# A token mixer: all reciprocal roots taken in one operation, and the rotation of v taken straight from PSUM with a second, permuted projection

## The chip, the cores and the metric

The kernel runs on one core of a Trainium2 chip. The time is device microseconds (us) of one execution, the median over several. A program on one core has five engines that run side by side, each through its own list of instructions in order, and wait for each other with semaphores: PE (TensorE, matmul), DVE (VectorE), ACT (ScalarE), POOL (GpSimd) and SP (SyncE, which here only issues DMAs).

## The reference, cut to what matters

The program is two layers over an input of 8 sequences of 512 tokens of 256 numbers: a state-space mixer and a small mixture of experts (layer 0), then a gated decay mixer and a mixture of eight experts (layer 1). All is float32. The change lies in the mixer of layer 1, whose reference begins so:

```python
xn = _rmsnorm(x, norm_scale)              # x * rsqrt(mean(x*x) + 1e-6), scaled, clipped
xc = conv(xn, conv_w) + conv_b            # 4 taps along the tokens, each channel by itself
xc = xc * sigmoid(xc)
fused = xc @ in_proj_w                    # 256 -> 768
dt_raw, v, gate_raw = split(fused, 3)
# _rope on v, 16 heads of 16 channels, half = 8, cos and sin of token and channel:
v1, v2 = v[..., :half], v[..., half:]
v = concatenate([v1*cos - v2*sin, v1*sin + v2*cos])
v_in = v * dt                             # dt = softplus(dt_raw + dt_bias), clipped
# then: cumulative sums with decay in chunks of 64 tokens, a head mix, the gate,
# an output projection, the residual, a layer norm
```

So the rotated v is v * cos + v' * sin, where v' has the two halves of each head exchanged and the sign of the first half is put into the table of sin.

## The kernel before, in words

`program` runs `layer0`, `layer1_mixer` and `layer1_experts` one after the other. Only `layer1_mixer` is touched. It goes over the 8 sequences in a pipeline of turns. In turn n the front stage works on sequence n, the project stage on n-1, the scan stage on n-2, the output stage on n-3, the routing stage on n-4 and the scatter on n-5, so that turns 0 to 4 fill the pipeline and turns 8 to 12 drain it. In a tile of [128 x 1024], 128 channels lie on the partitions and two blocks of 512 tokens beside each other; a block of 512 tokens fills one PSUM bank.

The order of the work is written out by hand. `STEPS` names the steps of a turn (norm, scan, turn, mix, project, carry, convolve, rotate, out, gate, end, route); `slots` gives every engine its steps in that order, and within a step the stages in the order of that engine's list. An engine never goes on to a later step while it waits in an earlier one.

What matters for the change, by engine:

- POOL, in its order: `norm` of the front stage takes the reciprocal root of 4 mean squares of the sequence (L1341, a power with exponent -0.5); `growing` multiplies the scan's input (L1369); `scatter` issues four indirect DMAs (L1396, L1398); `final` (L1375, L1378); `rotate` multiplies val by cos (L1352) and val_swap by sin (L1353); `norm` of the output stage takes another root and a shift (L1386, L1388); `rotate_sum` adds the two (L1356); `times_dt` multiplies by dt (L1361).
- ACT: `rows_out` copies the transposed rows out of PSUM (L1482); `normed` scales the tokens by the roots (L1414, waits for L1341); the exponentials of the scan (L1457, needs a table load); `first_taps` (L1420); `values` copies the projected v out of PSUM (L1436); softplus (L1442, L1444); silu (L1426); `gates` (L1450); the output's norm (L1472).
- DVE: the decays (L1600, L1603, and six small operations L1608 to L1615); `dt_in` (L1576); `gated` (L1641); `clip` (L1553); `sums` (L1620 to L1632); `choose` of the routing (L1666 to L1681); `swap`, a shuffle of val within the partitions into val_swap (L1584); `other_taps`, the convolution (L1561); `residual` and the moments (L1647, L1509, L1514, L1654, L1655); `place` (L1686 to L1698).
- PE: `mix` (L1789), the projections of dt (L1762), `rows_in` (L1814), `logits_in` (L1824), `norm_in` (L1751), the projections of v (L1762), `out` (L1801), `places_in` (L1831, L1832), the projections of the gate (L1762).

The six projections of a sequence go through two PSUM banks in turn (`proj`): dt0, dt1, v0, v1, gate0, gate1. A projection is two matmuls, and PE opens a bank only when its last content was drained. Matmuls in float32 stand in the trace as two instructions each, so "x8" is two projections. `Banks.open` is the wait of PE, `read` that of the reader, `drain` the release, `taken` a wait for a release.

Of the kernel before, what the change touches and what calls it, by code (L numbers as in the profile page):

```python
# [1127 lines left out]
def layer1_mixer(nc, keep, ctx, dram, arena, consts, xres, blocks, moe_weights, moe_loaded, empty, slots_dram, filled):  # L1128
# [10 lines left out]
    def count(name, per, credit=0):  # L1139
        return Count(sem(name), per, credit)  # L1140
# [8 lines left out]
    cut.take(EARLY * EXPERT_COLS)  # L1149
    w_in = cut.take(KD, 3 * D)  # L1150
    w_out = cut.take(KD, D)
# [14 lines left out]

    cos, sin = spread(table("cos"), 1, KD), spread(table("sin"), 1, KD)
    minus_half = cut.take(TILES)
    spare = cut.take(1)

    ms = cut.take(NT)
    inv = cut.take(NT)
    rstd = cut.take(2, TILES)
    clip_hi, clip_lo = cut.take(KD), cut.take(KD)
# [47 lines left out]
    front = banks("front", 0, [f"xn{k}" for k in range(KD)])  # L1222
    proj = banks("project", 2, [f"{n}{k}" for n in ("dt", "v", "gate") for k in range(KD)])
    outp = banks("output", 4, [f"mix{k}" for k in range(KD)] + [f"out{n}" for n in range(2)])
# [8 lines left out]
    ms_made, bounds_made = sem("mean_squares_made"), sem("bounds_made")  # L1233
    rstd_ready, xr_ready = count("rstd_ready", 1), count("xr_ready", 1)
    clip_ready, tap_ready = count("clipped", KD), count("first_tap_ready", KD)
# [76 lines left out]
    def _(pool):  # L1312
# [10 lines left out]
        pool.wait_ge(setup, 2)  # L1323
        rot_chain = Chain(pool, sem("pool_rotation_steps"), 3)
        final_chain = Chain(pool, sem("pool_final_steps"), 1)
# [8 lines left out]

        def front_stage(s):
            def norm():
                if first(s, 0):
                    pool.wait_ge(ms_made, 4)
                at = s.index * TILES
                given = ms[:, at:at + TILES] if isinstance(at, int) else ms[:, bass.ds(at, TILES)]  # L1340
                nc.gpsimd.tensor_tensor(rstd[:, s.par], given, minus_half, ALU.pow).then_inc(rstd_ready.sem, 1)  # L1341

            return {"norm": norm}
# [38 lines left out]
        def output_stage(s):  # L1382
            def norm():
                shift_chain.begin(s)
                pool.wait_ge(var1_ready.sem, var1_ready.upto(s))
                shift_chain.link(nc.gpsimd.tensor_tensor(rstd1, var1, minus_half, ALU.pow))  # L1386
                shift_chain.end()
# [15 lines left out]

        slots(pool, [(3, output_stage), (2, scan_stage), (1, project_stage), (0, front_stage), (5, scatter_stage)])

    @block.scalar
    def _(act):
        act.wait_ge(vec_ready, 16)

        def front_stage(s):  # L1410
            def normed():
                act.wait_ge(rstd_ready.sem, rstd_ready.upto(s))
                for j in range(TILES):
                    ins = nc.scalar.activation(xr[:, j], token_rows(s, j)[:, 0], ACT.Copy, scale=rstd[:, s.par, j:j + 1])  # L1414
                ins.then_inc(xr_ready.sem, 1)
# [14 lines left out]
        def project_stage(s):  # L1430
            def values():

                act.wait_ge(v_ready.sem, v_ready.upto(s, 0))
                for k in range(KD):
                    ps = proj.read(act, s, f"v{k}")
                    proj.drain(nc.scalar.copy(val[:, k], ps[:]), f"v{k}")  # L1436

            def softplus():
# [12 lines left out]

            return {"project": values, "convolve": softplus, "end": gates}

# [40 lines left out]
    def _(dve):  # L1494
# [76 lines left out]
        def project_stage(s):  # L1571
# [169 lines left out]
    def _(pe):  # L1741
# [16 lines left out]
        def project_stage(s):  # L1758
# [398 lines left out]
def laid_out(i):  # L2157

    def blocks(v):
# [16 lines left out]
                                blocks(i["L1_attn_dt_bias"])], 1),  # L2176
        "w_in1": i["L1_attn_in_proj_w"],
        "mix_rows": np.repeat(np.asarray(i["L1_attn_head_mix"]), L1_HD, 0),
# [25 lines left out]
```

## Time and profile before

| What | us |
|---|---|
| Median of three runs | 1252.2 (1245.93 to 1258.76) |
| Profiled execution, its own time | 1239.27 |
| Span of its instructions | 1237.5 |
| Mixer of layer 1 in it | about 616 to 925 |
| Busy over the span: PE, DVE, ACT, POOL | 1009.3, 815.8, 545.7, 530.0 |
| Mean granted clock of TensorE | 0.886 of full |

The span runs from the first instruction to the last; the profiled execution's own time is 1.8 us longer. It was 1.0% faster than the median of the three runs. Busy times are averages over three stages with different limits, so the mixer is read by itself below, from its timeline. A line of the timeline gives the start in us, the length in us, the engine, the line and operation, output and inputs, the shape, how many were merged, and in brackets how long the engine stood idle before and who released it.

### The profile page before, as it was taken

The page shows a single profiled execution, that of the slowest core. Times are in us where ns is not written, and L with a number is a line of the kernel's source. Part 1 is how long each engine was busy: PE and PEld are TensorE (multiplying, and loading weights), DVE is VectorE, ACT ScalarE, POOL GpSimd, SP SyncE. Part 2 cuts the span into 40 slices and gives each one's busy share as a digit, 9 for nine tenths or more (in the row PEclk, how much of TensorE's full clock was granted, in tenths as well). Part 3 has the DMA queues.
Part 4 walks back from the last instruction along what each step waited for, and adds up shares of the span by engine and source line. Part 5 has one row for each costly group of instructions (what it writes and reads, how often), then busy time and mean ns, then how long its engine had stood idle before and what let it go on. Part 6 is the DMA issues. An engine that isn't in the chain of part 4 may idle for free. (4 is left out here: it accounts for less than half of the span.)

```text
span 1237.5 us, 17686 instructions
## 1 busy us (share of the span) xinstructions
PE 1009.3 (82%) x5184; PEld 790.6 (64%) x5185; DVE 815.8 (66%) x1852; ACT 545.7 (44%) x775; POOL 530.0 (43%) x497
## 2 busy tenths in 40 slices
PE   2788898979898898988457777777637999999996
PEld 2566676758676676766323444444436989999996
DVE  3557687776868687866468888889842445554554
ACT  2544445453553445453154555554214344444441
POOL 2142626263352626354137758888730222222222
PEclk9788998988898898999578888888667999999998
DMA  7100000000000000000070000000025611111110
GB/s 231 23 1 14 1 15 1 6 10 0 14 0 14 1 14 0 5 10 1 3 275 0 1 0 18 17 17 18 30 73 197 219 50 34 34 34 41 33 34 5
DMA packets 31012, 46.16 MB, mean 37 GB/s; under 512 B 4653, under 2 KB 24750, under 8 KB 30704
## 3 DMA queue, kind: packets, MB, share of 16 engines
q1 hardware_dynamic: 21360, 31.47, 8.6%
q0 software_dynamic: 3408, 8.43, 1.8%
q10 hardware_dynamic: 6192, 5.68, 1.8%
q8 instruction: 19, 0.31, 0.1%
q14 instruction: 33, 0.27, 0.1%
HBM read 34.38 MB, written 11.05 MB: 37 GB/s over the span
## 5 line engine op out<-in xcount | busy, mean ns | idle before, releaser
L933 PE MATMUL l_bank<-l_split 128*128 128x512 f32 (+1 forms) x624 | 151.4, 387 | 9.9 <-DVE l_split L789 7.0
L2063 PE MATMUL moe_hidden<-l_buffers,xres 128*128 128x128 f32 x1248 | 150.3, 280 | 0.6 <-ACT xres L1994 0.6
L2063 PEld LDWEIGHTS moe_hidden<-l_buffers,xres 128*128 128x128 f32 x1248 | 147.0, 197 | 1.0 <-ACT xres L1994 1.0
L2072 PE MATMUL moe_out<-l_buffers 128*128 x624 | 141.0, 379 | 0.0
L933 PEld LDWEIGHTS l_bank<-l_split 128*128 128x128 f32 x624 | 112.4, 209 | 40.4 <-issue 16.9
L2072 PEld LDWEIGHTS moe_out<-l_buffers 128*128 128x128 f32 x624 | 115.6, 190 | 14.2
L1762 PE MATMUL l_bank<-l_buffers 128*128 128x512 f32 x192 | 102.2, 683 | 13.5 <-issue 6.2
L742 DVE SCALAR_TENSOR_TENSOR l_buffers<-l_bank,l_buffers 128x511 f32<-128x511 f32 (+2 forms) x120 | 89.0, 748 | 36.0 <-ACT l_buffers L577 33.2
L2000 ACT ACTIVATE l_buffers<-l_buffers 128x1024 f32<-128x1024 f32 x39 | 41.2, 1057 | 159.4 <-DVE l_buffers L2018 159.4
L1964 POOL TENSOR_TENSOR l_buffers<-l_buffers 128x1 f32<-128x1 f32 x39 | 22.2, 569 | 187.3 <-DVE l_buffers L2034 187.3
L506 POOL TENSOR_TENSOR l_buffers<-l_buffers 128x512 f32<-128x512 f32 x32 | 64.6, 2020 | 62.6 <-DVE l_buffers L832 62.3
L1046 PE MATMUL l_bank<-l_buffers 128*128 128x256 f32 x256 | 75.5, 446 | 19.0 <-ACT l_buffers L624 14.8
L1994 ACT COPY xres<-l_buffers 128x2048 f32 x39 | 73.7, 1891 | 18.5 <-issue 17.5
L1762 PEld LDWEIGHTS l_bank<-l_buffers 128*128 128x128 f32 x192 | 41.7, 225 | 62.8 <-issue 54.3
L1046 PEld LDWEIGHTS l_bank<-l_buffers 128*128 128x128 f32 x256 | 53.8, 222 | 42.6 <-DVE l_buffers L821 13.5
L457 POOL TENSOR_TENSOR l_buffers<-l_buffers 128x512 f32<-128x512 f32 x32 | 34.1, 1065 | 105.1 <-ACT l_buffers L552 105.1
L2018 DVE TENSOR_TENSOR l_buffers<-moe_hidden,l_buffers 128x1024 f32<-128x1024 f32 x39 | 47.8, 1225 | 45.0 <-PE moe_hidden L2063 45.0
L1068 PEld LDWEIGHTS l_bank<-l_buffers 128*128 128x128 f32 x512 | 61.3, 196 | 23.6 <-issue 19.7
L1068 PE MATMUL l_bank<-l_buffers 128*128 128x64 f32 x512 | 65.5, 282 | 1.7 <-DVE l_buffers L715 1.3
L577 ACT ACTIVATE l_buffers<-l_bank,l_buffers 128x512 f32<-128x512 f32 x40 | 31.0, 776 | 73.9 <-PE l_bank L933 73.9
L556 ACT ACTIVATE l_buffers<-l_bank 128x512 f32<-128x512 f32 x32 | 19.2, 599 | 99.9 <-PE l_bank L933 99.8
L2026 DVE TENSOR_TENSOR l_buffers<-moe_out,l_buffers 128x256 f32<-128x256 f32 x39 | 16.6, 425 | 67.1 <-PE moe_out L2072 67.1
(263 smaller groups left out, 2201.5 us busy)
## 6 DMA issues: line engine op xcount, KB each, us to landing
l_buffers<-in_w SPq DMA_DIRECT2D x16, 1024.0 KB, 6.4
l_buffers<-slots ACTq DMA_DIRECT2D x39, 129.0 KB, 2.2
xres<-in_x SPq DMA_DIRECT2D x1, 3584.0 KB, 16.8
l_buffers<-in_w_in SPq DMA_DIRECT2D x1, 1160.0 KB, 8.3
l_buffers<-in_tables SPq DMA_DIRECT2D x1, 1032.0 KB, 8.4
l_buffers<-l_buffers SPq DMA_DIRECT2D x8, 128.0 KB, 2.2
l_split<-l_own_hi SPq DMA_DIRECT2D x8, 128.0 KB
l_split<-l_own_lo SPq DMA_DIRECT2D x8, 128.0 KB
```

The lines of the kernel that those rows point to most:

```text
L457: nc.gpsimd.tensor_tensor(x_dt[:, j % 2].rearrange("p (h d) -> p h d", h=HEADS), x, spread(dt[:, s.par, j], 2, HEADDIM), ALU.mult).then_in ...
L506: nc.gpsimd.tensor_tensor(yg[:, j % 2], y[:, j % 2], z[:, j % 2], ALU.mult).then_inc(yg_ready.sem, 1)
L742: ins = nc.vector.scalar_tensor_tensor(out=a[:, back:], in0=ps[:, 0:SEQ - back], scalar=conv_w[:, m, TAPS - 1 - back:TAPS - back], in1=a[: ...
L933: ins = mm(ps, a, b, start=(i == 0), stop=(i + 1 == len(pairs)))
L1046: ins = mm(ps[:, 0:D], yg_t[:, j % 2, k], w_out[:, k], start=(k == 0), stop=(k == INNER // P - 1))
L1068: ins = mm(ps[:, c], mix[:, j % 2, h], x_dt[:, j % 2, c], start=True, stop=True)
L1762: ins = mm(ps[:], w_in[:, k, m * P:(m + 1) * P], xc[:, s.par, k], start=(k == 0), stop=(k == KD - 1))
L1994: nc.scalar.copy(w1_now[:, s.par], weights[:, bass.ds(e * EXPERT_COLS, KD * FF)]).then_inc(w1_ready.sem, 1)
L2000: nc.scalar.activation(h_t[:, s.par], h_t[:, s.par], ACT.Gelu_apprx_tanh).then_inc(gelu_ready.sem, 1)
L2018: nc.vector.tensor_tensor(h_t[:, s.par], hidden_t[s.par][:].rearrange("p (f t) -> p f t", f=FFB), spread(b1[:, bass.ds(e * FFB, FFB)], 2, ...
L2063: ins = mm(hidden_t[s.par][:, f * P:(f + 1) * P], w1_now[:, s.par, k * FF + f * P:k * FF + (f + 1) * P], x_t[:, s.par, k], start=(k == 0), ...
L2072: ins = mm(outs[s.par][:, 0:D], h_t[:, s.par, f], weights[:, bass.ds(e * EXPERT_COLS + (KD * FF + f * D), D)], start=(f == 0), stop=(f == ...
```

## The change

The mean squares of all 32 tiles of 128 tokens are known before the first turn. The changed kernel takes all their reciprocal roots in one POOL operation [128 x 32] ahead of the turns, and POOL's front stage goes; ACT's L1414 waits for it once, in turn 0. The projection matrix gets 256 more columns, a copy of the columns of v with the halves of each head exchanged. PE projects v0, v1, turned0, turned1 in the step where it projected v0, v1, through the same two banks. DVE, in the step where it shuffled, multiplies v0, v1 by cos and turned0, turned1 by sin, from PSUM into val and val_swap (four products of [128 x 512]), waits until the last is drained, and signals POOL. ACT's copies of v, DVE's shuffle and POOL's two products go; POOL keeps the sum, and waits for the signal in its step "gate".

```diff
-    w_in = cut.take(KD, 3 * D)
+    w_in = cut.take(KD, 4 * D)
...
-    proj = banks("project", 2, [f"{n}{k}" for n in ("dt", "v", "gate") for k in range(KD)])
+    proj = banks("project", 2, [f"{n}{k}" for n in ("dt", "v", "turned", "gate") for k in range(KD)])
...                                                                        # POOL
-        def front_stage(s):
-            def norm():
-                if first(s, 0):
-                    pool.wait_ge(ms_made, 4)
-                at = s.index * TILES
-                given = ms[:, at:at + TILES] if isinstance(at, int) else ms[:, bass.ds(at, TILES)]
-                nc.gpsimd.tensor_tensor(rstd[:, s.par], given, minus_half, ALU.pow).then_inc(rstd_ready.sem, 1)
...
+            def rotate_sum():
                 rot_chain.begin(s)
                 pool.wait_ge(swap_ready.sem, swap_ready.upto(s))
-                rot_chain.link(nc.gpsimd.tensor_tensor(val, val, cos, ALU.mult))
-                rot_chain.link(nc.gpsimd.tensor_tensor(val_swap, val_swap, sin, ALU.mult))
-
-            def rotate_sum():
                 rot_chain.link(nc.gpsimd.tensor_tensor(val, val, val_swap, ALU.add))
...
+        pool.wait_ge(ms_made, 4)
+        nc.gpsimd.tensor_tensor(inv, ms, minus_half, ALU.pow).then_inc(rstd_ready, 1)
...                                                                        # ACT
-                act.wait_ge(rstd_ready.sem, rstd_ready.upto(s))
+                if first(s, 0):
+                    act.wait_ge(rstd_ready, 1)
...
-            def values():
-                act.wait_ge(v_ready.sem, v_ready.upto(s, 0))
-                for k in range(KD):
-                    ps = proj.read(act, s, f"v{k}")
-                    proj.drain(nc.scalar.copy(val[:, k], ps[:]), f"v{k}")
...                                                                        # DVE
-            def swap():
+            def rotate():
+                if first(s, 0):
+                    dve.wait_ge(ready, 16 * LOADS)
+                dve.wait_ge(v_ready.sem, v_ready.upto(s, 0))
+                for name, factors, out in (("v", cos, val), ("turned", sin, val_swap)):
+                    for k in range(KD):
+                        ps = proj.read(dve, s, f"{name}{k}")
+                        proj.drain(nc.vector.tensor_tensor(out[:, k], ps[:], factors, ALU.mult), f"{name}{k}")
                 for k in range(KD):
-                    proj.taken(dve, s, f"v{k}")
-                nc.vector.memset(spare, 0.0)
-                nc.vector.stream_shuffle(val_swap.rearrange("p k t -> p (k t)"), val.rearrange("p k t -> p (k t)"),
-                                         [i ^ (L1_HD // 2) for i in range(32)]).then_inc(swap_ready.sem, 1)
-            return {"turn": dt_in, "convolve": swap}
+                    proj.taken(dve, s, f"turned{k}")
+                dve.sem_inc(swap_ready.sem, 1)
+            return {"turn": dt_in, "convolve": rotate}
...                                                                        # PE
             def values_in():
                 project("v0", 2)
                 project("v1", 3)
+                project("turned0", 6)
+                project("turned1", 7)
```

## Rows read from the trace of the kernel before

**Rows 1.** Timeline, POOL: the start of L1369 in turns 2 to 9.
```profile
659.68 2.35 POOL L1369 TENSOR_TENSOR l_buffers<-l_buffers 128x1024 f32<-128x1024 f32 x1 [4.25 <-ACT l_buffers L1457]
...
687.35 2.36 POOL L1369 TENSOR_TENSOR l_buffers<-l_buffers 128x1024 f32<-128x1024 f32 x1 [4.25 <-ACT l_buffers L1457]
...
715.89 2.35 POOL L1369 TENSOR_TENSOR l_buffers<-l_buffers 128x1024 f32<-128x1024 f32 x1 [4.36 <-ACT l_buffers L1457]
...
750.04 2.35 POOL L1369 TENSOR_TENSOR l_buffers<-l_buffers 128x1024 f32<-128x1024 f32 x1 [4.35 <-ACT l_buffers L1457]
...
783.28 2.35 POOL L1369 TENSOR_TENSOR l_buffers<-l_buffers 128x1024 f32<-128x1024 f32 x1 [4.36 <-ACT l_buffers L1457]
...
816.04 2.35 POOL L1369 TENSOR_TENSOR l_buffers<-l_buffers 128x1024 f32<-128x1024 f32 x1 [4.35 <-ACT l_buffers L1457]
...
844.48 2.34 POOL L1369 TENSOR_TENSOR l_buffers<-l_buffers 128x1024 f32<-128x1024 f32 x1 [0.92 <-ACT l_buffers L1457]
...
873.80 2.34 POOL L1369 TENSOR_TENSOR l_buffers<-l_buffers 128x1024 f32<-128x1024 f32 x1 [0.33 <-ACT l_buffers L1457]
```

**Rows 2.** Timeline, POOL within turn 6: a product that goes, and L1388.
```profile
797.08 2.36 POOL L1352 TENSOR_TENSOR l_buffers<-l_buffers 128x1024 f32<-128x1024 f32 x1
...
803.23 1.90 POOL L1388 TENSOR_TENSOR l_buffers<-l_buffers 128x4 f32<-128x4 f32 x1
```

**Rows 3.** Timeline, DVE: turn 6, and the shuffle of turns 4 and 8.
```profile
726.60 1.35 DVE L1584 STREAM_SHUFFLE l_buffers<-l_buffers 128x1024 f32<-128x1024 f32 x1
...
785.67 2.29 DVE L1620 TENSOR_TENSOR_SCAN l_buffers<-l_buffers 128x1024 f32<-128x1024 f32 x1 [1.95 <-POOL l_buffers L1369]
...
790.75 1.34 DVE L1584 STREAM_SHUFFLE l_buffers<-l_buffers 128x1024 f32<-128x1024 f32 x1
...
791.98 4.52 DVE L1561 SCALAR_TENSOR_TENSOR l_buffers<-l_bank,l_buffers 128x511 f32<-128x511 f32 x6
...
799.85 2.04 DVE L1654 TENSOR_SCALAR l_buffers<-l_buffers 128x4 f32<-128x4 f32 x1
...
858.51 1.30 DVE L1584 STREAM_SHUFFLE l_buffers<-l_buffers 128x1024 f32<-128x1024 f32 x1
```

**Rows 4.** Timeline, ACT: L1414 of turns 2 and 3, and the way to L1369 of turn 7.
```profile
655.46 1.71 ACT L1414 ACTIVATE l_buffers<-xres,l_buffers 128x256 f32<-128x256 f32 x4 [6.91 <-POOL l_buffers L1341]
...
683.13 1.71 ACT L1414 ACTIVATE l_buffers<-xres,l_buffers 128x256 f32<-128x256 f32 x4 [10.53 <-POOL l_buffers L1341]
...
807.98 1.07 ACT L1482 COPY l_buffers<-l_bank 128x512 f32<-128x512 f32 x2 [0.75 <-PE l_bank L1814]
...
811.83 1.70 ACT L1414 ACTIVATE l_buffers<-xres,l_buffers 128x256 f32 x4 [2.77 <-POOL l_buffers L1341]
...
814.85 1.06 ACT L1457 ACTIVATE l_buffers<-l_buffers 128x1024 f32<-128x1024 f32 x1
```

**Rows 5.** Instructions of line L1341: length min/median/max in ns.
```profile
L1341 POOL TENSOR_TENSOR l_buffers<-l_buffers x8: 1007/1012/1992, 618.1 to 810.7; 128x4 f32<-128x4 f32 x8
```

**Rows 6.** Timeline, layer 0: a DVE product of PSUM and SBUF.
```profile
607.89 0.69 DVE L904 TENSOR_TENSOR l_buffers<-l_bank,l_buffers 128x512 f32<-128x512 f32 x1 [3.30 <-PE l_bank L1119]
```

**Rows 7.** Timeline, PE: turns 6 and 7.
```profile
786.75 3.62 PE L1801 MATMUL l_bank<-l_buffers 128*128 128x256 f32 x16
...
797.26 5.40 PE L1789 MATMUL l_bank<-l_buffers 128*128 128x512 f32 x8 [2.50 <-POOL l_buffers L1378]
802.49 3.60 PE L1762 MATMUL l_bank<-l_buffers 128*128 128x512 f32 x8
...
829.95 3.70 PE L1789 MATMUL l_bank<-l_buffers 128*128 128x512 f32 x8 [2.26 <-POOL l_buffers L1378]
```

**Rows 8.** Windows of 1 us: busy of PE, PEld, DVE, ACT, POOL, then PEclk.
```profile
798.00:799.00 1.00, 1.00 (x3) 0.48 (x2) 1.00 (x4) 0.14 (x1) 1.00 (x1) 0.50 0.00 0
```

**Rows 9.** The page's costliest groups: the same power on one column.
```profile
L1964 POOL TENSOR_TENSOR l_buffers<-l_buffers 128x1 f32<-128x1 f32 x39 | 22.2, 569 | 187.3 <-DVE l_buffers L2034 187.3
```

**Rows 10.** DMA issues: the load of the mixer's projection matrix.
```profile
l_buffers<-in_w_in SPq DMA_DIRECT2D x1, 768.0 KB, 4.7
```

More of the change, by code:

```diff
@@ L1165, in table @@
         return tables[:, a:a + n]
-    cos, sin = spread(table("cos"), 1, KD), spread(table("sin"), 1, KD)
-    minus_half = cut.take(TILES)
+    cos, sin = table("cos"), table("sin")
+    minus_half = cut.take(NT)
     spare = cut.take(1)
@@ L1172, in layer1_mixer @@
     inv = cut.take(NT)
-    rstd = cut.take(2, TILES)
     clip_hi, clip_lo = cut.take(KD), cut.take(KD)
@@ L1233, in layer1_mixer @@
     ms_made, bounds_made = sem("mean_squares_made"), sem("bounds_made")
-    rstd_ready, xr_ready = count("rstd_ready", 1), count("xr_ready", 1)
+    rstd_ready, xr_ready = sem("rstd_ready"), count("xr_ready", 1)
     clip_ready, tap_ready = count("clipped", KD), count("first_tap_ready", KD)
@@ L1323, in _ @@
         pool.wait_ge(setup, 2)
-        rot_chain = Chain(pool, sem("pool_rotation_steps"), 3)
+        rot_chain = Chain(pool, sem("pool_rotation_steps"), 1)
         final_chain = Chain(pool, sem("pool_final_steps"), 1)
@@ L1333, in mix_weights @@
                                         ALU.mult).then_inc(made, 1)
-        def front_stage(s):
-            def norm():
-                if first(s, 0):
-                    pool.wait_ge(ms_made, 4)
-                at = s.index * TILES
-                given = ms[:, at:at + TILES] if isinstance(at, int) else ms[:, bass.ds(at, TILES)]
-                nc.gpsimd.tensor_tensor(rstd[:, s.par], given, minus_half, ALU.pow).then_inc(rstd_ready.sem, 1)
-            return {"norm": norm}
         def project_stage(s):
@@ L1385, in norm @@
                 pool.wait_ge(var1_ready.sem, var1_ready.upto(s))
-                shift_chain.link(nc.gpsimd.tensor_tensor(rstd1, var1, minus_half, ALU.pow))
+                shift_chain.link(nc.gpsimd.tensor_tensor(rstd1, var1, minus_half[:, 0:TILES], ALU.pow))
                 shift_chain.end()
@@ L1402, in scatter_stage @@
             return {"mix": scatter}
-        slots(pool, [(3, output_stage), (2, scan_stage), (1, project_stage), (0, front_stage), (5, scatter_stage)])
+        pool.wait_ge(ms_made, 4)
+        nc.gpsimd.tensor_tensor(inv, ms, minus_half, ALU.pow).then_inc(rstd_ready, 1)
+        slots(pool, [(3, output_stage), (2, scan_stage), (1, project_stage), (5, scatter_stage)])
     @block.scalar
@@ L1411, in normed @@
             def normed():
-                act.wait_ge(rstd_ready.sem, rstd_ready.upto(s))
+                if first(s, 0):
+                    act.wait_ge(rstd_ready, 1)
                 for j in range(TILES):
-                    ins = nc.scalar.activation(xr[:, j], token_rows(s, j)[:, 0], ACT.Copy, scale=rstd[:, s.par, j:j + 1])
+                    at = s.index * TILES + j
+                    scale = inv[:, at:at + 1] if isinstance(at, int) else inv[:, bass.ds(at, 1)]
+                    ins = nc.scalar.activation(xr[:, j], token_rows(s, j)[:, 0], ACT.Copy, scale=scale)
                 ins.then_inc(xr_ready.sem, 1)
@@ L1450, in gates @@
                     proj.drain(nc.scalar.activation(gate[:, s.par, k], ps[:], ACT.Tanh, scale=0.5), f"gate{k}")
-            return {"project": values, "convolve": softplus, "end": gates}
+            return {"convolve": softplus, "end": gates}
         def scan_stage(s):
@@ L2176, in laid_out @@
                                 blocks(i["L1_attn_dt_bias"])], 1),
-        "w_in1": i["L1_attn_in_proj_w"],
+        "w_in1": np.concatenate([i["L1_attn_in_proj_w"],
+                                 np.asarray(i["L1_attn_in_proj_w"])[:, D + (np.arange(D) ^ (L1_HD // 2))]], 1),
         "mix_rows": np.repeat(np.asarray(i["L1_attn_head_mix"]), L1_HD, 0),
```

## The prediction

> **What bounds the kernel now.** The profile by slices shows three stages; only the second, the mixer of layer 1, is touched, so I read its timeline, engine by engine. I mark a turn by the start of POOL's L1369, since every engine's work hangs on it: from there to the same point a turn later is 32.76 us in turn 6 [rows 1]. The reader should follow one such turn, at t = 0 at 783.28. DVE's L1620 starts at 2.39, the shuffle at 7.47, the taps L1561 at 8.70; L1654, the end of the moments, starts at 16.57 and lasts 2.04 us for four columns, for POOL's second product runs beside it [rows 2, 3]. L1388 on POOL ends at 21.85 [rows 2]. Behind it POOL has the sum, the product with dt and the root L1341, and only then can ACT's L1414 start, after 2.77 us of idling [rows 4]; L1414 (1.70), a table load (1.32 us to the start of L1457) and L1457 (1.06) lead to the next L1369. So the turn is a ring through POOL, DVE, POOL and ACT. PE is in it only for the short transposes ahead of L1482; POOL's list is what ends last. In turn 3 the wait of L1414 for POOL's root is 10.53 us [rows 4].
>
> **What goes.** Two products of 2.36 us [rows 2] and the root of 1.01 us [rows 5] per turn on POOL, the shuffle of 1.34 us on DVE, two copies on ACT. In the ring of turn 6 only these parts count: the stretch of L1654 beyond about 0.2 us (1.8 us), the shuffle (1.3), and the 2.77 us of ACT. The last is not all won: POOL now waits at L1386 with the sum and the dt product behind it, but these are done in about 5.6 us, sooner than ACT's way of 8.2 (2.85 from L1388's end to L1482, then 5.31) [rows 2, 4]. ACT's copies lie beside other work and give nothing, except in turn 1.
>
> **What comes.** Four DVE products: 0.69 us each, the row of PSUM by SBUF [rows 6], bounds 0.6 and 0.8. They have one operand in PSUM, like L1561, whose 4.52 us hold beside a busy POOL, so I give them no stall. Two more projections: a pair takes 3.60 us [rows 7]. By the sum of busy times this is cheap. The order is not. `turned0` uses the bank of v0, and v0 is now drained by DVE in its step "convolve", behind `sums` and `choose`, no longer by ACT as soon as it is projected. So PE stops after v1, at about 3 in the ring, and starts turned0 only when DVE has done its first product: 7.47 + 0.69 + 0.1 = 8.25. Queued behind the waiting projection on PE are L1801, the places, the gates, `mix`, dt and `rows_in`; on DVE, behind the products that wait for turned0 and turned1, the taps, the residual and the moments; on POOL, behind L1386, the sum.
>
> **The clock.** PE would have idled some 5 us there. After 2.50 us of idling the eight instructions of L1789 took 5.40 us, with a granted clock of 0.50 in the stretch (1.2 GHz); after 2.26 us they took 3.70 [rows 7, 8]. So I price a restart at 1.7 us. I charge it to turns 3 to 8, where PE would idle 3.7 us or more, +10.5 us in all; with a clock that held, the sum below would be that much less. The Trainium skill ("TensorE: Matmul & The Clock Gate", section "HAM oscillation — how this bites in real kernels") tells of idle gaps between short groups of matmuls that throw the clock back every time. [...]
>
> **The new ring, turn 6.** PE: 8.25 + 3.60 + 1.7 = 13.55 for turned1; then L1801 3.62, gates 3.60, `mix` 3.70, dt 3.60 [rows 7] give 28.1, the transposes 0.7, and from L1482 the 5.31 us of ACT [rows 4]: 34.1. About 0.6 more (my estimate) for the small matmuls of the places and for DVE, whose gated products and clip now push L1620 back: 34.7. DVE: last product and signal 14.3, then 7.87 from the taps to L1654 and 0.2 for it [rows 3], 3.24 from there to L1388's end, 2.85 and 5.31: 33.8. PE is the later one, by little. Each turn becomes 34.7 us, against 32.76.
>
> **All turns**, the same addition with what each turn lacks or meets (intervals of before from rows 1):
> - To turn 2, -0.9. The power on 128 x 32 is not in the trace: 0.57 us for one column [rows 9], 1.01 for four [rows 5], so 0.148 a column and 5.15 us, bounds 1.0 and 8.1 (eight times the four). ACT starts 4.1 us later, and DVE's first rotation ends 2 us later still; given back: ACT's 6.91 us before L1414 [rows 4] and DVE's and POOL's mutual stalls there.
> - Turn 2, 27.67 to 21.9. No output stage yet. DVE starts the products at 6.3, PE idles only some 2.1 us, so no restart: products and signal 5.1, taps 4.5, the decays 3.9; L1414 no longer waits its 10.53 us for POOL, and L1457 ends at 21.8. -5.8.
> - Turn 3, 28.54 to 33.5. No routing, DVE-bound: 6.85 + 6.85 (products with restart) + 8.1 + 11.7 (L1655 to the next ring). +4.95.
> - Turn 4, 34.15 to 37.25. No scatter, so `choose` meets POOL's `final` as before, and the products start at 10.6, where the shuffle started at 10.71 [rows 3]. PE's chain as in turn 6. +3.1.
> - Turns 5 and 6, 33.24 and 32.76 to 34.7: +1.45 and +1.95.
> - Turn 7, 28.44 to 33.0. Turn 8 has no front, so before, too, L1414 and its wait were absent; only the price is left. +4.55.
> - Turn 8, 29.32 to 29.2. Before, the shuffle came 14.03 us after L1369 [rows 3], because the small decays met POOL's L1369 and `choose` met `final`. DVE would now have them done 0.3 us ahead of L1369, and the products start at 7.8; that pays for them. -0.1.
>
> Sum: -0.9 - 5.8 + 4.95 + 3.1 + 1.45 + 1.95 + 4.55 - 0.1 = +9.2 us. Nothing changes after. The projection matrix loads 1024 KB instead of 768 KB (4.7 us to land [rows 10], so up to 1.6 more); PE needs it after the first silu, itself 4.1 us later, so it costs nothing, and 1.6 us if that cover were gone. The sum stands against the profiled execution: 1239.27 + 9.2 = 1248.5. That execution lay 12.9 us under the median, so for medians I add it to 1252.2: 1261.4.
>
> **Rivals.**
> - Faster: POOL's list was the bound, and what leaves it is won. The two products are 4.7 us on POOL, against 2.8 for four on DVE [rows 2, 6]. If turned0 and turned1 cost DVE no wait, the products with signal last 2.85 instead of 6.85 in six turns and 5.1 in turn 2: 9.2 - 24 - 2.3 = -17, 1235. The Trainium skill ("GPSIMD Engine Reference", section "Engine selection") has two-input elementwise work on VectorE for this reason. For it: POOL's L1341 does release L1414. Against it: the bank order forbids turned0 before DVE's first product. Chance 0.12.
> - Slower: in turn 8 DVE loses its 0.3 us. If L1369 starts before the last small decay, that one waits 2.3 us, `choose` falls behind `final`, and the products start at 14.0 again, +6.2: +15.4, 1267.6. The point is whether L1615 begins before L1369. A clock that stays low over turned1 as well works the same way, +1.7 a turn in six turns, 1271.6. Together 0.35.
> - The change does nothing that can be seen: a held clock, 9.2 - 10.5 = -1.3, 1250.9. This is the lower end of the forecast's own case.
>
> **How the numbers follow.** Forecast, 1261.4, with its own range 1250 to 1266: 0.53. About 1%, 12.5 us, is what can be told from no change. Faster by more: the first rival, 0.12. Slower by more: the second, and the top of the forecast, 0.40. Within: 0.48. The range takes in the low-clock end (1271.6), the long power (+3) and dear products (+2) above, the held clock, a short power (-4) and half of the first rival below: 1241 to 1277.
>
> **What would show it.** Right: PE idle for 4 to 6 us in front of the fifth instruction of the values' projections, released by DVE's new product; L1414 released by L1482's engine order and never by POOL; rings of 34 to 35 us in turns 5 and 6 and of about 22 in turn 2; POOL idle for 8 us before L1386, released by L1655; one power of about 5 us. Wrong: rings near 31 us, or DVE never waiting for the turned banks; then POOL was the bound all along.

## The result: 0.6% slower, and what the profile after shows

The median of the changed kernel is 1261.09 us (1250.3 to 1270.94, 20 runs), beside 1251.09 us (1245.77 to 1259.95, 20 runs) for the kernel before. The ratio is 1.0062, 95% interval [1.0037, 1.0087]; ratios here are of the fast runs alone (for after, the 16 of 20 within 1.5% of its fastest), so they need not be the quotient of the medians. That is slower by less than the 1% that can be told in the sense of the prediction. The profiled execution took 1250.30 us, with a span of 1248.5 us.

The turns are read as in [rows 1], by the start of the product of the scan's input (L1369 before, L1355 after). "Start" is the time from the mixer's first POOL operation to that of turn 2, "end" from that of turn 9 to POOL's last L1396 (L1382 after), the small operation ahead of the mixer's last four indirect DMAs. All times in us:

| | start | 2 | 3 | 4 | 5 | 6 | 7 | 8 | end | mixer |
|---|---|---|---|---|---|---|---|---|---|---|
| before | 42.08 | 27.67 | 28.54 | 34.15 | 33.24 | 32.76 | 28.44 | 29.32 | 44.18 | 300.38 |
| forecast of the changes | -0.9 | -5.8 | +4.95 | +3.1 | +1.45 | +1.95 | +4.55 | -0.1 | 0 | +9.2 |
| after | 40.52 | 21.79 | 31.14 | 37.16 | 33.63 | 34.78 | 32.62 | 27.24 | 46.01 | 304.89 |
| measured change | -1.56 | -5.88 | +2.60 | +3.01 | +0.39 | +2.02 | +4.18 | -2.08 | +1.83 | +4.51 |

So the mixer, the only part that was changed, grew by 4.5 us in this pair of profiles. Layer 0, which was not touched, gave way to it at 627.0 us instead of 617.6, and what follows took 2.9 us less. 4.5 + 9.4 - 2.9 makes the 11.0 us between the two spans: most of that difference is not the change.

What the power ahead of the turns did is best seen in ACT's waits. First, from the view by line of L1414 before, what ACT idled for (us and times):

```profile
  POOL l_buffers L1341: 42.5, 7
```

And the same of L1405, its successor, in the changed kernel:

```profile
  POOL l_buffers L1391: 17.5, 1
```

Seven waits became one, in turn 0, for an operation of 5.43 us. Where the time went instead is in the view by line of the projections (L1751) of the changed kernel. The first part tells what PE idled for, the second who idled for PE:

```profile
its engine sat idle before it (us, times) until:
...
  DVE l_buffers L1571: 53.8, 15
...
who waited for it (us, times):
  DVE l_buffers L1571: 27.9, 18
```

PE and DVE wait for each other over the two banks. The view adds up the idle times of the matmuls and of the weight loads, which run beside each other: 23.8 of the 53.8 us stand before matmuls (7 times), and only these can be set beside DVE's 27.9. Turn 6, from 791.28, is the timeline to compare with [rows 2 to 4, 7] (start, length, engine and line, in brackets the idle time before and its releaser):

```profile
799.71 1.29 DVE L1571 TENSOR_TENSOR l_buffers<-l_bank,l_buffers 128x512 f32<-128x512 f32 x2
800.45 5.40 PE L1751 MATMUL l_bank<-l_buffers 128*128 128x512 f32 x8 [2.50 <-DVE l_buffers L1571]
804.17 0.69 DVE L1571 TENSOR_TENSOR l_buffers<-l_bank,l_buffers 128x512 f32<-128x512 f32 x1 [3.17 <-PE l_bank L1751]
805.89 0.69 DVE L1571 TENSOR_TENSOR l_buffers<-l_bank,l_buffers 128x512 f32<-128x512 f32 x1 [1.03 <-PE l_bank L1751]
...
815.03 1.04 POOL L1372 TENSOR_TENSOR l_buffers<-l_buffers 128x4 f32<-128x4 f32 x1 [10.26 <-DVE l_buffers L1644]
...
816.47 3.60 PE L1751 MATMUL l_bank<-l_buffers 128*128 128x512 f32 x8
818.12 2.08 ACT L1456 ACTIVATE l_buffers<-l_buffers 128x256 f32<-128x256 f32 x4 [4.30 <-POOL l_buffers L1374]
820.25 1.09 PE L1805 MATMUL l_bank<-consts,l_buffers 128*128 128x128 f32 x8 [0.19 <-ACT l_buffers L1456]
...
821.91 1.71 ACT L1405 ACTIVATE l_buffers<-xres,l_buffers 128x256 f32 x4
```

PE idles 2.50 us for the first product, comes back slow (5.40 us for a pair of projections), and DVE waits 3.17 and 1.03 us for the two permuted banks. POOL, which ended last before, now stands idle for 10.26 us. L1405 follows at once behind L1466 and waits for no root. Two chains meet at the transposes L1805: PE's own ends at 816.47 + 3.60 = 820.07, that of DVE, POOL and ACT at 818.12 + 2.08 = 820.20. In turn 5 PE's chain was the later one, by 1.4 us: the transposes there start at 785.47 with no wait, and ACT was through at 784.03.

The other pairs of permuted projections, in turns 2, 3, 4, 5, 7 and 8 (turn 2 merged with the gates behind it):

```profile
674.50 7.15 PE L1751 MATMUL l_bank<-l_buffers 128*128 128x512 f32 x16 [1.70 <-DVE l_buffers L1571]
...
696.23 3.71 PE L1751 MATMUL l_bank<-l_buffers 128*128 128x512 f32 x8 [3.31 <-DVE l_buffers L1571]
...
731.88 5.57 PE L1751 MATMUL l_bank<-l_buffers 128*128 128x512 f32 x8 [7.38 <-DVE l_buffers L1571]
...
766.01 5.40 PE L1751 MATMUL l_bank<-l_buffers 128*128 128x512 f32 x8 [3.98 <-DVE l_buffers L1571]
...
834.42 5.40 PE L1751 MATMUL l_bank<-l_buffers 128*128 128x512 f32 x8 [4.05 <-DVE l_buffers L1571]
...
867.08 3.71 PE L1751 MATMUL l_bank<-l_buffers 128*128 128x512 f32 x8 [0.91 <-DVE l_buffers L1571]
```

Four of the seven were slow (5.4 to 5.6 us), three were not (3.6 to 3.7). Windows of 1 us show the granted clock (the number behind the five engines): full (2.4 GHz) in turn 3, half (1.2 GHz) in turn 6.

```profile
697.00:698.00 1.00, 1.00 (x3) 0.38 (x2) 0.00 (x0) 1.00 (x1) 0.92 (x2) 1.00 0.06 16
...
802.00:803.00 1.00, 1.00 (x2) 0.34 (x1) 0.00 (x0) 0.98 (x2) 0.92 (x2) 0.50 0.00 0
```

### The profile page after: what moved, and what is told of

It reads as the page before. It is cut to its first block and busy times, and to the rows that moved or that the text cites. A ratio compares the mean times of both kernels' runs of the same rounds, so it can differ in the third digit from the quotient of the medians.

```text
span 1248.5 us, 17809 instructions
## 1 busy us (share of the span) xinstructions
PE 1032.0 (83%) x5248; PEld 797.1 (64%) x5249; DVE 805.8 (65%) x1860; ACT 537.6 (43%) x759; POOL 479.7 (38%) x474
## 5 line engine op out<-in xcount | busy, mean ns | idle before, releaser
L1751 PE MATMUL l_bank<-l_buffers 128*128 128x512 f32 x256 | 136.1, 682 | 36.4 <-DVE l_buffers L1571 23.8
L1751 PEld LDWEIGHTS l_bank<-l_buffers 128*128 128x128 f32 x256 | 54.2, 220 | 107.2 <-issue 68.3
L742 DVE SCALAR_TENSOR_TENSOR l_buffers<-l_bank,l_buffers 128x511 f32<-128x511 f32 (+2 forms) x120 | 89.0, 748 | 38.2 <-ACT l_buffers L577 35.4
L1046 PEld LDWEIGHTS l_bank<-l_buffers 128*128 128x128 f32 x256 | 54.8, 225 | 42.9 <-ACT l_buffers L624 13.2
L1068 PEld LDWEIGHTS l_bank<-l_buffers 128*128 128x128 f32 x512 | 62.9, 200 | 24.7 <-issue 20.5
```

The costliest lines, as they stand in the source:

```text
L742: ins = nc.vector.scalar_tensor_tensor(out=a[:, back:], in0=ps[:, 0:SEQ - back], scalar=conv_w[:, m, TAPS - 1 - back:TAPS - back], in1=a[: ...
L1046: ins = mm(ps[:, 0:D], yg_t[:, j % 2, k], w_out[:, k], start=(k == 0), stop=(k == INNER // P - 1))
L1068: ins = mm(ps[:, c], mix[:, j % 2, h], x_dt[:, j % 2, c], start=True, stop=True)
L1751: ins = mm(ps[:], w_in[:, k, m * P:(m + 1) * P], xc[:, s.par, k], start=(k == 0), stop=(k == KD - 1))
```

## The experiments

Each kernel is named by its label. Times and ratios are against the kernel before on the same chip; the table has the profiled mixer of each, as above.

| | start | 2 | 3 | 4 | 5 | 6 | 7 | 8 | end | mixer | ratio |
|---|---|---|---|---|---|---|---|---|---|---|---|
| before_again | 42.15 | 27.67 | 28.61 | 34.15 | 33.24 | 32.77 | 28.45 | 27.06 | 43.48 | 297.58 | |
| after_again | 40.48 | 21.79 | 31.13 | 37.15 | 33.63 | 34.80 | 32.63 | 36.30 | 46.03 | 313.94 | |
| power_alone | 42.22 | 22.86 | 31.75 | 31.19 | 28.69 | 29.25 | 27.41 | 29.28 | 44.18 | 286.83 | 0.9895 |
| rotation_alone | 36.71 | 24.48 | 34.18 | 41.28 | 35.29 | 36.82 | 32.28 | 35.15 | 46.02 | 322.21 | 1.0165 |
| pe_later | 40.59 | 21.80 | 31.11 | 37.01 | 32.72 | 32.32 | 31.19 | 26.61 | 44.35 | 297.70 | 0.9987 |
| both_later | 42.21 | 21.80 | 30.05 | 33.24 | 30.00 | 30.10 | 28.32 | 24.96 | 46.01 | 286.69 | 0.990 |
| after_wait | 40.43 | 21.81 | 31.13 | 37.14 | 33.63 | 34.79 | 32.98 | 28.09 | 43.89 | 303.89 | 1.0051 |
| after_warm | 41.76 | 21.09 | 31.13 | 38.12 | 31.94 | 33.12 | 32.62 | 27.28 | 46.02 | 303.08 | 1.0159 |
| after_warm_again | 42.20 | 23.05 | 31.14 | 37.38 | 33.64 | 33.10 | 33.63 | 35.07 | 47.64 | 316.85 | |
| after_warm_wait | 42.20 | 23.04 | 31.14 | 37.38 | 33.61 | 33.14 | 33.98 | 28.09 | 44.35 | 306.93 | 1.0028 |
| power_split_wait | 38.37 | 23.52 | 28.50 | 31.19 | 28.05 | 29.95 | 27.79 | 28.75 | 43.95 | 280.07 | 0.982 |
| both_split_wait | 38.29 | 22.21 | 31.23 | 33.70 | 30.29 | 31.80 | 28.38 | 27.72 | 43.60 | 287.22 | 0.982 |

My theory was that the change is a gain and a loss: the roots that leave POOL's list give time, and the permuted projection costs more than that, because it stands behind DVE's products in the same step. The rivals: the rotation itself is dear (its matmuls, its DVE time), or the slow clock is.

**The two halves.** power_alone is the kernel before with all roots in one operation:

```diff
-        slots(pool, [(3, output_stage), (2, scan_stage), (1, project_stage), (0, front_stage), (5, scatter_stage)])
+        pool.wait_ge(ms_made, 4)
+        nc.gpsimd.tensor_tensor(inv, ms, minus_half, ALU.pow).then_inc(rstd_ready, 1)
+        slots(pool, [(3, output_stage), (2, scan_stage), (1, project_stage), (5, scatter_stage)])
```

> The kernel before with the one power alone; the rotation as before. Ring theory (POOL's root behind the sum and the dt product held ACT's L1414): the power costs about 4.4 us at the start; turn 2 wins 5 us, turns 3 to 6 win 1.8 to 2.7 us each, so the mixer is about 14 us shorter than before, near 1.1% of the whole. Rival, that POOL's list was not in the ring: 0 to +4 us. Rival, that what changed lies in layer 0 and not in the mixer: no change of the mixer's length.

Measured: 1236.82 us, ratio 0.9895 [0.9863, 0.9926], mixer 13.6 us shorter than before. In turn 6 POOL still has both products (the second is shown), and is through with them 0.24 us before the moments that its next root needs are there:

```profile
806.43 2.35 POOL L1343 TENSOR_TENSOR l_buffers<-l_buffers 128x1024 f32<-128x1024 f32 x1
809.03 1.04 POOL L1376 TENSOR_TENSOR l_buffers<-l_buffers 128x4 f32<-128x4 f32 x1 [0.24 <-DVE l_buffers L1650]
...
814.43 3.22 POOL L1351 TENSOR_TENSOR l_buffers<-l_buffers 128x1024 f32<-128x1024 f32 x1
820.03 2.36 POOL L1359 TENSOR_TENSOR l_buffers<-l_buffers 128x1024 f32<-128x1024 f32 x1 [2.38 <-ACT l_buffers L1452]
```

The turn ends by ACT (L1452), no longer by POOL, whose sum and product with dt are done 2.38 us earlier. One 1 us operation a turn was worth far more than 1 us, because ACT stood behind everything that POOL did ahead of it.

rotation_alone is the other half: the changed kernel with a root per turn on POOL as before.

> The changed kernel with the root of each sequence taken in its turn on POOL again. Ring theory: the start is 4.4 us shorter than in the changed kernel, turns 3 to 6 lose 2 to 3.6 us each because L1414 again waits behind POOL's sum and dt product, so about 7 us more than the changed kernel and 11 to 12 us more than before (+0.9%). Rival, DVE busy time alone (four products for one shuffle, +1.4 us a turn): about equal to before. Rival, POOL's relief counts: 10 us faster than before.

Measured: 1271.64 us, ratio 1.0165 [1.0127, 1.0203], mixer 21.8 us longer than before and 17.3 longer than after, more than expected. Of this, 7.9 us against after are turn 8 alone:

```profile
873.57 2.34 POOL L1366 TENSOR_TENSOR l_buffers<-l_buffers 128x1024 f32<-128x1024 f32 x1 [0.92 <-ACT l_buffers L1447]
...
873.58 2.37 DVE L1610 SCALAR_TENSOR_TENSOR l_buffers<-l_buffers 128x16 f32<-128x16 f32 x1
...
888.27 5.31 PE L1757 MATMUL l_bank<-l_buffers 128*128 128x512 f32 x8 [5.59 <-DVE l_buffers L1577]
```

The rest, 13.9 us over before, is close to what was expected. The two ratios multiply to 0.9895 * 1.0165 = 1.0058, beside 1.0062 for both together: within the intervals the gain and the loss add up. In the profiled mixers the sum is -13.6 + 21.8 = +8.2, beside +4.5 and, in a second profile below, +13.6.

**Which wait costs.** pe_later moves only PE's permuted projections, behind the places:

```diff
                 project("v1", 3)
-                project("turned0", 6)
-                project("turned1", 7)

             def gates_in():
+                project("turned0", 6)
+                project("turned1", 7)
```

> The changed kernel with PE projecting turned0 and turned1 after the output projection and the places, in front of the gates. Ring theory: PE no longer stands still in front of turned0 and the clock holds, but DVE still waits in front of its third product, now for 3.6 us of output projection instead of a low clock; each turn is 0.3 to 1 us shorter than in the changed kernel, the mixer 2 to 5 us. Rival, that PE's queue behind turned0 is the whole loss: 2 to 3 us a turn, 12 to 18 us. Rival, DVE busy time: no change against the changed kernel.

Measured: 1247.86 us, ratio 0.9987 [0.9961, 1.0013], mixer 7.2 us under after (4.8 of it in turns 5 to 7), a little past the upper end and well short of the rival. The view by line of its projections shows why; the first line is what PE idled for, the second who idled for PE:

```profile
  DVE l_buffers L1571: 6.2, 10
...
  DVE l_buffers L1571: 24.3, 18
```

The 53.8 us went down to 6.2 (of the matmuls alone, 23.8 to 2.1), and yet most of the loss stayed, 10.9 us over power_alone: DVE still waits 24.3 us in its own list, with the taps, the residual and the moments queued behind it.

both_later also moves DVE's products of the permuted banks to the next step ("rotate"), behind the taps:

```diff
-            return {"turn": dt_in, "convolve": rotate}
+            return {"turn": dt_in, "convolve": rotate, "rotate": rotate_turned}
```

> As the run with PE's later projection, and DVE does its taps between the products of v and those of turned. Ring theory (the waits of DVE for turned and of PE for v0 are the loss): DVE finds both turned banks filled after its taps, L1655's counterpart comes about 4 us sooner, PE's chain then ends at 31.8 us a turn; 2.5 to 3 us a turn under the changed kernel in six turns, 15 to 19 us in all, and about 1% under the kernel before. Rival, DVE busy time (same operations in another order): no change against the changed kernel. Rival, PE bound: ring stays at 34 us.

Measured: 1237.04 us, ratio 0.990 [0.9867, 0.9932], mixer 18.2 us under after, as expected. Its projections (L1756; the products are L1566), read as above:

```profile
  DVE l_buffers L1566: 32.9, 21
...
  DVE l_buffers L1566: 3.9, 4
```

DVE's wait is what fell from run to run: 27.9 us, 24.3, then 3.9, and the last step took 11.0 us off the mixer while PE's matmuls idled more for DVE than in pe_later (12.7 us of the 32.9, against 2.1). The mixer is level with power_alone (286.69 and 286.83), with the same instructions on PE and DVE as the changed kernel. As a sum, then, the permuted projection and the four products neither cost nor gain here, and the place where they stood is the loss.

By turns it is not level. Turns 4 to 7, the full ones, are 5.1 us longer than in power_alone (121.66 against 116.54; after has 138.19). Turns 2, 3 and 8 are 7.1 us shorter and the end 1.8 longer; 4.3 of the 7.1 are turn 8, whose length is a toss, as the next part shows. Turn 6 of both_later has the reason for the longer turns, with the transposes of power_alone as the last line:

```profile
795.40 3.71 PE L1756 MATMUL l_bank<-l_buffers 128*128 128x512 f32 x8 [1.93 <-DVE l_buffers L1566]
...
803.15 2.08 ACT L1456 ACTIVATE l_buffers<-l_buffers 128x256 f32<-128x256 f32 x4 [3.41 <-POOL l_buffers L1374]
805.83 1.03 PE L1810 MATMUL l_bank<-consts,l_buffers 128*128 128x128 f32 x8
...
814.22 1.09 PE L1809 MATMUL l_bank<-consts,l_buffers 128*128 128x128 f32 x8 [1.69 <-ACT l_buffers L1467]
```

In both_later the transposes follow PE's own list without a wait, 0.6 us behind ACT's 805.23 (and so in turns 3 to 7), so PE is now what ends last, with the longer list and the 1.93 us in it. In power_alone PE waits 1.69 us for ACT. In the full turns the place of the work is thus 16.5 of the 21.7 us by which after is longer than power_alone, and 5.1 us stay.

**Turn 8.** The kernels before and after were profiled once more.

> The kernel before, unchanged, profiled a second time. If the 9.4 us by which layer 0 was longer in the profile of the changed kernel come from run to run: layer 0 again differs by several us from the 617.6 us of the first profile, while the mixer repeats its 300.4 us within 2 us. If layer 0 depends on the kernel: 617 to 619 us again.

> The changed kernel, unchanged, profiled a second time. The mixer took 304.9 us in the first profile. If turn 8 was a coin flip (the last small decay and POOL's L1355 began at the same 858.68): either again 27 us in turn 8, or near 34 to 35 us as in the run with the rotation alone, then about 312 us for the mixer. If it is no coin flip: 304 to 306 us.

The intervals repeat within 0.1 us, except turn 8 (and 0.7 us at the end in before). In before it is 29.32 us in one profile and 27.06 in the other, with the last small decay at 2.38 and 0.18 us. In after it is 27.24 us in one profile and 36.30 in the other. Timeline of the first:

```profile
858.68 2.42 POOL L1355 TENSOR_TENSOR l_buffers<-l_buffers 128x1024 f32<-128x1024 f32 x1 [0.92 <-ACT l_buffers L1441]
...
858.68 0.18 DVE L1604 SCALAR_TENSOR_TENSOR l_buffers<-l_buffers 128x16 f32<-128x16 f32 x1
...
886.13 2.19 DVE L1599 TENSOR_SCALAR l_buffers<-l_buffers 128x16 f32<-128x16 f32 x1
```

And of the second:

```profile
866.48 2.34 POOL L1355 TENSOR_TENSOR l_buffers<-l_buffers 128x1024 f32<-128x1024 f32 x1 [0.91 <-ACT l_buffers L1441]
...
866.49 2.37 DVE L1604 SCALAR_TENSOR_TENSOR l_buffers<-l_buffers 128x16 f32<-128x16 f32 x1
...
875.25 2.47 DVE L1662 TENSOR_TENSOR l_buffers<-l_buffers,consts 128x32 f32<-128x32 f32 x1
...
881.18 6.45 PE L1751 MATMUL l_bank<-l_buffers 128*128 128x512 f32 x8 [6.13 <-DVE l_buffers L1571]
```

DVE's last small decay (128 x 16) starts with POOL's product in one and 0.01 us behind it in the other. Then it lasts 2.37 us instead of 0.18, DVE's routing falls behind `final` on POOL (L1662: 2.47 us), the products come late, PE idles 6.13 us and restarts slowly, 9 us in all. The starts on record do not tell the two cases apart: in after_warm, below, the decay also starts 0.01 us behind POOL's product (859.07 and 859.06), yet lasts 0.18 us, and the product 2.42 instead of 2.34, as in the first profile here. So what decides is not to be seen in these starts. The Trainium skill ("SBUF — State Buffer", section "Who interferes with whom") says that a DVE operation with two inputs in SBUF contends with a GpSimd operation that reads SBUF, and that the order of issue decides which of the two blocks. The lengths agree with it that one of the two is held up, L1604 in one profile and L1355 by 0.08 us in the other; the order of issue itself is not in the trace.

after_wait takes the order out of chance: POOL's product also waits for the last small decay.

```diff
                 pool.wait_ge(grow_ready.sem, grow_ready.upto(s))
+                pool.wait_ge(carry_arg.sem, carry_arg.upto(s))
```

> The changed kernel with one more wait: POOL's L1355 waits until the last small decay of DVE is done. Collision theory: turn 8 is 27 us in every run, the mixer 303 to 306 us, and the median is a few us under that of the changed kernel if some of its runs collide (ratio to before near 1.003). Rival, that no run of the changed kernel collides: the same time as the changed kernel, 1.006, or a little more for the wait.

Measured: 1256.17 us, ratio 1.0051 [1.0020, 1.0083]. By time this tells nothing, as both expected values lie in the interval. By the profile the order is as meant, POOL's L1356 released by the small decay L1605:

```profile
862.73 0.18 DVE L1605 SCALAR_TENSOR_TENSOR l_buffers<-l_buffers 128x16 f32<-128x16 f32 x1
...
863.08 2.36 POOL L1356 TENSOR_TENSOR l_buffers<-l_buffers 128x1024 f32<-128x1024 f32 x1 [1.28 <-DVE l_buffers L1605]
```

Turn 8 is 28.09 us, the end 43.89 instead of 46.01.

**The clock.** after_warm puts two extra matmuls into the gap between v1 and turned0, to see what the slow restart is worth:

```diff
                 project("v1", 3)
+                for _ in range(2):
+                    mm(bank[7][:], w_in[:, 0, 0:P], xc[:, s.par, 0], start=True, stop=True)
                 project("turned0", 6)
```

> The changed kernel with two more matmuls (1.7 us at full clock) into an idle PSUM bank between v1 and turned0, so that PE idles 1.7 us less in front of turned0; their result is not used. Clock theory (a low clock after idling costs 1.7 us a turn): turns 5 to 7 keep the clock and become 1.5 to 1.7 us shorter each, turn 4 not, turn 8 0.8 us longer; mixer about 4 us under the changed kernel. Rival, that the clock is of no matter because DVE's own waits end last: no change or longer.

Measured: 1268.12 us (1251.76 to 1274.19), ratio 1.0159 [1.0111, 1.0206], slower, although its profile has a mixer of 303.08 us, 1.8 under after where 4 were expected. Turns 5, 6 and 7 in it:

```profile
769.75 3.71 PE L1751 MATMUL l_bank<-l_buffers 128*128 128x512 f32 x8 [1.79 <-DVE l_buffers L1571]
...
802.51 3.71 PE L1751 MATMUL l_bank<-l_buffers 128*128 128x512 f32 x8 [1.18 <-DVE l_buffers L1571]
...
834.80 5.40 PE L1751 MATMUL l_bank<-l_buffers 128*128 128x512 f32 x8 [1.89 <-DVE l_buffers L1571]
```

Where the clock held, the turn was 1.7 us shorter (turns 5 and 6): this is the price of a slow pair. But 1.79 us of idling kept it and 1.89 us lost it. The profiled execution was the fastest of six (1251.76), so two more kernels asked what the others did:

> The changed kernel with the two extra matmuls, once more, for a second profile. If the start order in turn 8 is what made its runs slower: turn 8 35 to 37 us instead of 27.3 with the other turns as in its first profile, and a time of 1258 to 1274. Rival: turn 8 stays at 27 to 28 and other turns are longer than in its first profile (turns 5 and 6 at 33.6 and 34.8 again, or layer 0 longer).

> The changed kernel with the two extra matmuls of 128 columns between v1 and turned0, and POOL also waiting for the last small decay. If the extra matmuls made the kernel slower because turn 8 met the later start order in most of its runs, this takes that away: turn 8 28, end 44, mixer about 302, time 1.000 to 1.004 of before. Rival: the extra matmuls themselves cost time in most runs (the clock falls elsewhere in the mixer); then time stays near 1.014 with turn 8 at 28.

The second profile (1261.71 us) has turn 8 in the late order, 35.07 us, but not the other turns of the first: turn 5 is 33.64 again. The last two lines are the first profile's, with the short turn 8 of 27.28 us:

```profile
859.42 2.34 POOL L1355 TENSOR_TENSOR l_buffers<-l_buffers 128x1024 f32<-128x1024 f32 x1 [0.92 <-ACT l_buffers L1441]
...
859.43 2.38 DVE L1604 SCALAR_TENSOR_TENSOR l_buffers<-l_buffers 128x16 f32<-128x16 f32 x1
...
859.06 2.42 POOL L1355 TENSOR_TENSOR l_buffers<-l_buffers 128x1024 f32<-128x1024 f32 x1 [0.92 <-ACT l_buffers L1441]
...
859.07 0.18 DVE L1604 SCALAR_TENSOR_TENSOR l_buffers<-l_buffers 128x16 f32<-128x16 f32 x1
```

With the wait added the time is 1257.13 us, ratio 1.0028 [0.9993, 1.0064], inside the 1.000 to 1.004 expected, with turn 8 at 28.09. Against the second profile turn 8 and the end are 10.3 us shorter, so they can be the larger part of the 16 us or so between the two ratios; how often after_warm's other runs had the late order is not known. Its mixer of 306.93 us, however, missed the expected 302: turn 5 was back at 33.61, and turn 7 was 1.4 us longer than in after. The extra matmuls are no reliable cure for the restart.

**A version that beats both.** power_split_wait is power_alone with the wait of after_wait and the power cut in two, so that turn 0 waits for four columns only:

```diff
-        nc.gpsimd.tensor_tensor(inv, ms, minus_half, ALU.pow).then_inc(rstd_ready, 1)
+        for a, b in ((0, TILES), (TILES, NT)):
+            nc.gpsimd.tensor_tensor(inv[:, a:b], ms[:, a:b], minus_half[:, a:b], ALU.pow).then_inc(rstd_ready, 1)
```

> The kernel before with all roots ahead of the turns, but as two operations (the 4 columns of the first sequence, then the other 28), and with POOL's multiplication of the scan's input also waiting for the last small decay. The one-operation power held the first turn by 5.4 us; four columns took 1.0 us. If that delay and the start order of POOL and DVE in turns 8 and 9 are all that is left in the way: start of the mixer some 4 us shorter than in the run with the power alone (38 instead of 42.2), turns 8 and 9 shorter by 1 to 3 us together, mixer 280 to 283 us against 286.8; time 0.985 of before. Rival: the start is bound by the loads and by DVE's rotation of the first sequence, and the split gives nothing: start 41 to 42, mixer 285 to 287, time 0.989.

Measured: 1231.87 us (1225.06 to 1234.62), ratio 0.982 [0.978, 0.986], mixer 280.07, start 38.37, as expected; against power_alone turn 8 and the end gave 0.8 us together, a little under it, and turn 3 is 3.25 us shorter than in power_alone, which I had not expected. The two powers, merged into one line with the shape of the first:

```profile
630.41 5.78 POOL L1397 TENSOR_TENSOR l_buffers<-l_buffers 128x4 f32<-128x4 f32 x2
```

both_split_wait adds the same two edits to both_later.

> The changed kernel with PE's permuted projections and DVE's products of them in the next step of the turn (as in the run with both later), the power split as in the other run of this kind, and POOL waiting for the last small decay. If the rotation on DVE and PE is worth something once nothing waits for a bank: start 38, turns as with both later, last stretch 44 instead of 46, mixer 280 to 283 us against 286.7, time 0.986 of before and level with the split power alone, so that the second projection has cost and gained nothing. Rival: the start stays at 42, mixer 284 to 287, time 0.99.

Measured: 1238.51 us, ratio 0.982 [0.9763, 0.9877]. The start is 38.29 as expected, but the mixer of its profile is 287.22, not 280 to 283. That profile is of the longest of its six runs (1221.38 to 1241.96 us), so little can be built on it. One part can be read: in turns 5 and 6 PE idles 1.94 us ahead of the gates' projections, and they were slow in one of them.

```profile
775.18 3.71 PE L1759 MATMUL l_bank<-l_buffers 128*128 128x512 f32 x8 [1.94 <-DVE l_buffers L1569]
...
805.34 5.40 PE L1759 MATMUL l_bank<-l_buffers 128*128 128x512 f32 x8 [1.94 <-DVE l_buffers L1569]
```

The cause of the rest (1.2 us in turn 3, 2.8 in turn 8 against both_later) stays open. By time it also stays open whether the permuted projection is better or worse than the shuffle, once placed later: the intervals of the two kernels overlap. The full turns speak against it, with the 5.1 us over power_alone above.

## Why the prediction was right, and where it was not

The time and the sign came as forecast: +10.0 us between the medians against +9.2, the ratio within 1%. Not every step did:

- **The ring through POOL, DVE, POOL and ACT: right.** power_alone shows it directly, with 13.6 us for taking one short operation per turn off POOL's list.
- **The bank order: right, and the core of it.** PE idles in front of the fifth instruction of the values' projections, released by L1571, and POOL idles ahead of L1372 (10.26 us; I said 8). both_later shows that this order is the loss, 18.2 us; in the full turns it is 16.5 of 21.7 us.
- **The products' price: right.** 0.69 us, and no stall beside a busy POOL (1.29 us for two at 799.71, beside POOL's indirect DMAs and L1361; all 32 took 0.678 to 0.693). The Trainium skill ("SBUF — State Buffer", section "Who interferes with whom") has it that a DVE operation with at most one input in SBUF, outside DVE's two-port modes, does not contend with GpSimd; the trace agrees with these 1.29 us.
- **The power: close.** 5.43 us against 5.15; the start was 1.56 us shorter, not 0.9.
- **PE is the later chain, by little: not so in turn 6.** There the two chains ended at 820.07 (PE) and 820.20 (DVE, POOL, ACT); in turn 5 PE was the later, by 1.4 us. The interval, 34.78 against 34.7, hid this, but pe_later did not: with PE's wait gone, DVE's kept most of the loss.
- **The restart: right size, wrong places.** 1.7 us, as after_warm shows, but I charged it to six turns and it came in four (4 to 7). In turn 3 PE idled 3.31 us and the clock held; in turn 8 PE idled only 0.91. The charge in turns 3 and 8 is 3.4 of the 4.7 us by which the mixer's sum was too long. Six restarts at 1.7 us are 10.2 us, not the 10.5 of the prediction, so its held-clock case is -1.0, or 1251.2.
- **Turn 8: a toss, not a number.** The forecast of 29.2 us named the 0.3 us by which the small decays would be ahead of POOL. They start together to 0.01, and the turn is 27.24 or 36.30. The second is my slower rival, priced 35.4; it happened in one of two profiles. I gave it 0.35 with another, and carried the better case in the sum. The 29.32 us of before that I set it against were a toss too: the second profile of before has 27.06.
- **"Nothing changes after": wrong.** The end grew by 1.83 us. Of this 1.4 are the clock again: the output projection there takes 5.11 us, at a granted clock of 0.50 in its first three microseconds, where before, pe_later and after_wait take 3.70 and have ends of 44.18, 44.35 and 43.89. DVE's small decay L1599 at 886.13, beside POOL's L1355, lasts 2.19 us, but that is not enough for it: in pe_later it lasts as long. What makes the clock low there is not shown. The output projection of after:

```profile
910.28 5.11 PE L1792 MATMUL l_bank<-l_buffers 128*128 128x256 f32 x16
```

- **Turn 5** was 1.06 us under: PE restarted 8.36 us into it (766.01 - 757.65), 0.8 earlier than in turn 6, for which I had added 0.6.
- **The total** is thus partly luck. Over the nine intervals +4.5 us was measured where +9.2 was summed, and +13.6 with the second profile (313.94 - 300.38); the medians' +10.0 lies between. Against the second profile of before (297.58) the two are +7.3 and +16.4. That the forecast of 1248.5 us for the profiled execution lies near its 1250.30 is chance: 9.4 us of it are a longer layer 0.
- **The faster rival** (POOL's list was the bound) had a true premise, and power_alone's 0.9895 is its gain. Its condition, that turned0 and turned1 cost DVE no wait, is what failed. Where it nearly holds, in both_later (3.9 us), the time is 0.990 of before.

What I should have done is price the two parts of the change separately. The diff holds two independent edits, one worth -13.6 us and one worth +18.1 (304.89 - 286.83), and my working, by turns, never showed that one of them was worth keeping alone.

## What to carry to other kernels

Where engines run lists in a fixed order, a short operation on the list that ends last can cost many times its length, and work put ahead of a wait costs whatever is queued behind that wait: look for the engine whose wait has the ring behind it, not for the number of microseconds that an engine idles (taking 21.7 us of PE's matmuls' waits away, from after to pe_later, gave 7.2 us; taking 20.4 us of DVE's away, from pe_later to both_later, gave 11.0). Price each independent edit of a change by itself. And a place that ends one engine's waits can put another engine's list last: see what ends last again after each move. Where two operations on DVE and POOL start within a tenth of a microsecond of each other, fix their order with a semaphore or treat the turn as a toss in every estimate.

## What the runs showed of the hardware

- The length of PE's idling did not by itself decide whether the clock fell: 3.31 us kept it (turn 3 of after), 1.89 us lost it (turn 7 of after_warm), and the same 1.94 us did both in one kernel (both_split_wait). The fall need not come while PE idles: in turn 6 of after the clock was still full from 799 to 800, in the gap, and half from 801; in turn 7 of after_warm it was 0.96 from 835 to 836, with the pair under way since 834.80, and 0.50 from 836.
- Layer 0, the same code in all kernels, gave way to the mixer between 617.6 and 637.5 us in the profiles, while the mixer's intervals of before and after repeat to 0.1 us, but for turn 8 and the end. So spans of single profiles can differ by 20 us with no part in it for a change in the mixer; the intervals inside it are what can be compared. What makes layer 0 longer stays open.
- GpSimd's power costs by its columns: 1.01 us for four [rows 5], 5.43 for 32, 5.78 for 4 and 28 together.
- A small DVE operation beside a POOL product of [128 x 1024] took 0.18 or 2.38 us with the same starts on record, 0.01 us apart (after_warm and its second profile).
